# Sums of squares of the attention heads: by ScalarE's accumulator, head by head, in place of a VectorE reduction over eight heads

**Trace summary.** One profiled execution on the slowest core, in us unless ns is written; L12 is line 12 of the kernel. 1 busy time (PEld: TensorE's weight loads), 2 busy tenths in 40 slices (PEclk: granted clock), 3 DMA queues, 4 the chain that ended last, 5 costly groups with the idle time before them and its releaser, 6 DMA issues.

```text
span 497.8 us, 21888 instructions; the slowest of 8 cores (494.4 to 497.8 us)
## 1 busy us (share of the span) xinstructions
PE 447.9 (90%) x6496; PEld 339.5 (68%) x6496; DVE 428.4 (86%) x2537; ACT 275.6 (55%) x1239; POOL 323.5 (65%) x698
## 2 busy tenths in 40 slices
PE   0499999999999999999999999999999967699995
PEld 0498777766776677677767766776677645377774
DVE  2799999999999999999999999999999934799961
ACT  1456764565666566655665566566555432365651
POOL 1449884477877887877688678867885755023443
PEclk9999999555555555555555555555555569799999
DMA  7970000000020011001000200020002002514341
GB/s 160 335 271 3 3 4 4 23 5 3 4 66 3 3 25 46 2 4 45 24 3 4 55 15 3 3 68 2 5 3 67 3 2 66 165 66 149 113 164 65
DMA packets 10406, 25.56 MB, mean 51 GB/s; under 512 B 1712, under 2 KB 1712, under 8 KB 9904
## 3 DMA queue, kind: packets, MB, share of 16 engines
q1 hardware_dynamic: 9712, 23.60, 15.3%
q10 hardware_dynamic: 576, 0.56, 0.6%
HBM read 15.77 MB, written 8.39 MB: 49 GB/s over the span
## 4 chain that ended last, share of the span: by engine, by line
PE 44%; DVE 24%; issue 14%; POOL 8%; ACT 6%; DMA 2%; POOLq 1%; ACTq 0%; DVEq 0%
PE psum L537 17%; PE psum L525 12%; DVE tanh_delta L1071 5%; DVE stage_out L1029 5%; DVE psum L1048 5%; PE psum L643 5%; POOL pd_part L1338 3%; PE psum L600 3%; DMA bias_col<-bias_c 2%; PE psum L452 2%; ACT tanh_f L799 2%; POOL head_rms L1348 2%; ACT tanh_step L799 1%; PE psum L620 1%; DVE x_tile L1044 1%
## 5 line engine op out<-in xcount | busy, mean ns | idle before, releaser
L537 PE MATMUL psum<-tanh_delta,coup_hi 128*128 128x16 f16 x4096 | 151.6, 175 | 12.2 <-DVE tanh_delta L1071 5.3
L537 PEld LDWEIGHTS psum<-tanh_delta,coup_hi 128*128 128x128 f16 x4096 | 129.5, 105 | 25.4 <-DVE tanh_delta L1071 18.8
L799 ACT ACTIVATE tanh_f<-stage_out 128x32 f32<-128x32 f32 x384 | 71.8, 226 | 115.2 <-DVE stage_out L1029 114.7
L537 PEld LDWEIGHTS psum<-tanh_moved,coup_lo 128*128 128x128 f16 x1000 | 59.7, 123 | 74.5 <-issue 69.0
L1029 DVE TENSOR_TENSOR stage_out<-psum,known 128x32 f32<-128x32 f32 x512 | 82.7, 188 | 7.8 <-issue 1.3
L537 PE MATMUL psum<-tanh_moved,coup_lo 128*128 128x16 f16 x1000 | 75.2, 186 | 1.2 <-DVE stage_out L1029 0.7
L525 PE MATMUL psum<-wqkv_lo,xg_hi 128*128 128x512 f32 (+1 forms) x114 | 76.1, 697 | 0.0
L1338 POOL TENSOR_TENSOR pd_part<-p_part,drive 128x64 f32<-128x64 f32 x192 | 59.3, 323 | 23.6 <-ACT p_part L789 22.6
L525 PE MATMUL psum<-wqkv_hi,xg_lo 128*128 128x512 f32 (+1 forms) x125 | 73.8, 639 | 0.0
L525 PE MATMUL psum<-wqkv_hi,xg_hi 128*128 128x512 f32 (+1 forms) x132 | 73.0, 618 | 0.0
L1048 DVE SCALAR_TENSOR_TENSOR psum<-stage_out,psum 128x64 f32<-128x64 f32 x320 | 68.8, 222 | 1.6 <-issue 1.4
(11 more groups left out here) (147 smaller groups left out, 889.6 us busy)
## 6 DMA issues: line engine op xcount, KB each, us to landing
v_scratch<-v_row SPq DMA_DIRECT2D x16, 256.0 KB
x_all<-v_scratch SPq DMA_DIRECT2D x8, 512.0 KB, 4.2
wqkv_f<-w_qkv SPq DMA_DIRECT2D x1, 3072.0 KB, 26.0
x_all<-x_T SPq DMA_DIRECT2D x4, 512.0 KB, 25.7
wemb_f<-w_emb SPq DMA_DIRECT2D x1, 2048.0 KB, 16.6
x_scratch<-x_row SPq DMA_DIRECT2D x8, 256.0 KB
x_in<-x_scratch SPq DMA_DIRECT2D x8, 256.0 KB, 5.0
out<-wemb_f SPq DMA_DIRECT2D x8, 256.0 KB, 4.2
```

The costliest lines, as they stand in the source:

```text
L537: mm = pe.matmul(ps_chunk(chunk), w[:, k, chunk * P:(chunk + 1) * P], x[:, k, :], start=(anew and k == 0 and chunk % 2 == 0), stop=(k == C ...
L799: act.activation(tanh_of(n)[:, half], stage_in(n)[:, half], ACT.Tanh, scale=to_q[s]).then_inc(tanh_f32_ready, 1)
```

**Old kernel.**

- median of 3 runs: 498.71 us (498.65 to 499.66)
- profiled execution: 499.45 us, span of its slowest core 497.8 us
- TensorE matmul busy: 447.9 us, 90% of the span
- VectorE busy: 428.4 us, 86%
- ScalarE busy: 275.6 us, 55%
- GpSimd busy: 323.5 us, 65%
- chain that ended last: PE 44%, DVE 24%, issue 14%, POOL 8%, ACT 6%

**Computes.**

```python
def rk4_step(q, p, drive):            # four derivatives, each one needing the one before
    dq = q - q**3/3 - p + drive + tanh(q) @ coupling.T + bias
    dp = EPSILON * (q + ALPHA - BETA * p)
    ...
x = x + scan(rk4_step, (cond, cond), x)           # q after each of the steps
xn = rms_norm(x, g_norm) * (1 + scale) + shift    # scale, shift from cond @ W_emb + b_emb
q, k, v = heads(xn @ W_qkv)
q, k = rms_norm(q, g_q), rms_norm(k, g_k)         # over the 32 columns of each head
o = softmax(q @ k.T * d**-0.5) @ v
x = x + o + o @ W_out
```

**Change tried.** Each head has a Square of 32 columns of its own on ScalarE, whose accumulator writes the sum of the squares; 32 of these replace four Squares of 256 columns in each of the seven tiles. They are issued two or three to a slot, in slots 23 to 25, 27 to 29, 35 to 37 and 39 to 41. The four VectorE sums of a tile go, and with them the deferring of small operations in their slots. GpSimd's roots stay where they were and wait for eight heads each. The last tile keeps its sums on VectorE; only its semaphore counts change.

```diff
-        HEAD_SQ_AT, HEAD_SUM_AT, HEAD_ROOT_AT, HEAD_NORM_AT = [23, 25, 34, 38], [25, 29, 37, 41], [26, 30, 38, 42], [28, 32, 40, 44]
+        HEAD_ROOT_AT, HEAD_NORM_AT = [26, 30, 38, 42], [28, 32, 40, 44]
+        HEADS_AT = [23, 23, 24, 24, 24, 25, 25, 25, 27, 27, 28, 28, 28, 29, 29, 29,
+                    35, 35, 36, 36, 36, 37, 37, 37, 39, 39, 40, 40, 40, 41, 41, 41]
...
-                    for j in (j for j in range(4) if HEAD_SQ_AT[j] == i):
-                        square_heads(tile, j)
+                    for head in (head for head in range(2 * HEADS) if HEADS_AT[head] == i):
+                        sum_head(tile, head)
...
-            def square_heads(tile, j):
-
-                k = 4 * tile + j
-                act.wait_ge(qk_row_ready, k + 1)
-                if k >= 2:
-                    act.wait_ge(qk_sum_ready, k - 1)
-                act.activation(qk_sq[:, j % 2, :], qk_row[:, j * PIECE:(j + 1) * PIECE], ACT.Square).then_inc(qk_sq_ready, 1)
+            def sum_head(tile, head):
+
+                k = 2 * HEADS * tile + head
+                if head % 8 == 0:
+                    act.wait_ge(qk_row_ready, 4 * tile + head // 8 + 1)
+                    if tile:
+                        act.wait_ge(head_eps_ready, 4 * (tile - 1) + head // 8 + 1)
+                if k >= HEADS:
+                    act.wait_ge(qk_sum_ready, k - HEADS + 1)
+                act.activation(qk_sq[:, head // 8 % 2, head % 8 * D:(head % 8 + 1) * D], qk_row[:, head * D:(head + 1) * D], ACT.Square,
+                               accum_out=head_sum[:, head:head + 1]).then_inc(qk_sum_ready, 1)
...
-            def sum_heads(tile, j):
-
-                heads = slice(j * HEADS // 2, (j + 1) * HEADS // 2)
-                if tile:
-                    dve.wait_ge(head_eps_ready, 4 * (tile - 1) + j + 1)
-                dve.tensor_reduce(head_sum[:, heads], qk_sq[:, j % 2, :].rearrange("p (h d) -> p h d", d=D), AX.X,
-                                  ALU.add)._wait_ge(qk_sq_ready, 4 * tile + j + 1).then_inc(qk_sum_ready, 1)
...
             def stage1(t):
 
                 n = STAGES * t + 1
-                for tile, j in heads_at(n):
-                    sum_heads(tile, j)
-                if not heads_at(n):
-                    add_to(base[:, 1, :], q1[:, :], GAIN[1][0], pd_part[:, 1, :])._wait_ge(pd_ready, STAGES * t + 2).then_inc(base_ready, 1)
-                    add_to_p(t, 1)
+                add_to(base[:, 1, :], q1[:, :], GAIN[1][0], pd_part[:, 1, :])._wait_ge(pd_ready, STAGES * t + 2).then_inc(base_ready, 1)
+                add_to_p(t, 1)
                 background(n)
                 tanh_change(n, 0)
                 tanh_change(n, 1)
                 find_own(n)
-                if heads_at(n):
-                    add_to(base[:, 1, :], q1[:, :], GAIN[1][0], pd_part[:, 1, :])._wait_ge(pd_ready, STAGES * t + 2).then_inc(base_ready, 1)
-                else:
-                    start_base2(t)
+                start_base2(t)
                 find_known(n)
-                if heads_at(n):
-                    start_base2(t)
-                else:
-                    end_base2(t)
+                end_base2(t)
...
-                pool.wait_ge(qk_sum_ready, done + pieces)
+                pool.wait_ge(qk_sum_ready, 8 * (done + pieces))
```

More of the change, by code:

```diff
@@ L849, in _ @@
                 background(slot)
-            act.wait_ge(qk_sum_ready, 4 * LAST)
+            act.wait_ge(qk_sum_ready, 2 * HEADS * LAST)
             for k, part in enumerate((1, 0)):
                 if k:
-                    act.wait_ge(qk_sum_ready, 4 * LAST + 2)
+                    act.wait_ge(qk_sum_ready, 2 * HEADS * LAST + HEADS)
                 act.wait_ge(qk_row_ready, 4 * LAST + 2 * k + 2)
                 act.activation(qk_sq[:, :, :].rearrange("p k n -> p (k n)"), qk_row[:, part * N:(part + 1) * N],
-                               ACT.Square).then_inc(qk_sq_ready, 2)
+                               ACT.Square).then_inc(qk_sq_ready, 1)
             for half in range(2):
@@ L933, in background @@
                         mean_square(tile)
-            def heads_at(slot):
-                return [(tile, HEAD_SUM_AT.index(i)) for tile, i in at(slot) if i in HEAD_SUM_AT]
             def norm_heads(part):
@@ L982, in last_tile @@
                     dve.wait_ge(head_eps_ready, 4 * LAST)
-                    dve.wait_ge(qk_sq_ready, 4 * LAST + 2 * k + 2)
-                    dve.tensor_reduce(head_sum[:, heads], qk_sq[:, :, :].rearrange("p k (h d) -> p (k h) d", d=D), AX.X, ALU.add).then_inc(qk_sum_ready, 2)
+                    dve.wait_ge(qk_sq_ready, k + 1)
+                    dve.tensor_reduce(head_sum[:, heads], qk_sq[:, :, :].rearrange("p k (h d) -> p (k h) d", d=D), AX.X, ALU.add).then_inc(qk_sum_ready, HEADS)
                 norm_heads(1)
@@ L1141, in stage2 @@
                 n = STAGES * t + 2
-                heads = heads_at(n - 1)
-                if heads:
-                    end_base2(t)
                 add_to(base[:, 3, :], q1[:, :], GAIN[3][0], pd_part[:, 3, :])._wait_ge(pd_ready, STAGES * t + 4).then_inc(base3_step, 1)
-                if t and not heads:
+                if t:
                     add_x1(t - 1)
@@ L1153, in stage2 @@
                 find_known(n)
-                add_to_p(t, 1 if heads else 2)
+                add_to_p(t, 2)
             def stage3(t):
                 n = STAGES * t + 3
-                heads = heads_at(n - 2)
                 dve.wait_ge(input_ready, 2 * n)
                 add_to(base[:, 3, :], stage_out[1][:, :], GAIN[3][2], base[:, 3, :])._wait_ge(base3_step, 2 * t + 2).then_inc(base_ready, 1)
-                add_to_p(t, 2 if heads else 3)
+                add_to_p(t, 3)
                 background(n)
@@ L1166, in stage3 @@
                 find_own(n)
-                if heads:
-                    add_to_p(t, 3)
                 find_known(n)
-                if heads and t:
-                    add_x1(t - 1)
             def find_scale():
@@ L1223, in _ @@
                 background(slot)
-                for tile, j in heads_at(slot):
-                    sum_heads(tile, j)
             last_tile()
@@ L1353, in norm_heads @@
                 pool.wait_ge(head_rms_ready, 4 * tile + j + 1)
-                pool.wait_ge(qk_sq_ready, 4 * tile + j + 1)
+                pool.wait_ge(qk_sum_ready, 8 * (4 * tile + j + 1))
                 pool.tensor_tensor(row, row, head_rms[:, j * HEADS // 2:(j + 1) * HEADS // 2].unsqueeze(2).to_broadcast([P, HEADS // 2, D]),
```

**Estimate beforehand.** The recurrence was taken to set the pace, about 1.45 us a slot. Heads on ScalarE cost 16 us, VectorE's removed sums gain 3 us: net 13 us slower, about 511 us, range 502 to 522.

**Outcome.** The edit saved 0.8% of the run time.

The changed kernel takes 494.81 us (494.66 to 495.08, 4 runs) where the kernel before took 498.68 us in the same comparison: ratio 0.992, interval 0.9902 to 0.9937. It is faster by 0.8%; the forecast was 511 us. The span of the slowest core fell from 497.8 to 493.4 us. That core's mean granted TensorE clock was 0.667 before and 0.981 after, but that isn't the gain: before, cores 1 and 7 at 0.667 and 0.984 spanned 497.8 and 497.6 us, and after, cores 2 and 1 at 0.668 and 0.981 spanned 492.8 and 493.4.

A forecast was written before the change was run, and what follows sets the result against it.

The forecast's parts named there:

- 16 us for the heads on ScalarE: ScalarE, seven tiles: head work beyond the gaps ahead of the tanhs costs some 2.3 us a tile, 16 us in all.
- the gain on VectorE: VectorE, slots of the 28 sums of 0.41 us: their removal gains 0.1 us each, 3 us.
- The price of a head: ScalarE: a Square of 32 columns, about 0.15 us, and a partly overlapped accumulator read, estimated at 0.30 us (0.25 to 0.34).
- the mean gap ahead of a tanh: ScalarE: 115.2 us of waiting over 192 slots, 0.60 us a slot, against 0.8 us of heads in a mean slot.
- the full slot 27: ScalarE, slot 27: two drive copies of 0.87 us already reach the next tanh, so its two heads add 0.6 us.
- 0.7 given back: ScalarE: two of a tile's twelve slots lose a Square of 0.40 us, which gives back about 0.7 us.
- The way named as the strongest to the other side: Read hides almost wholly, a head under 0.2 us fits its gap, half of 28 x 0.35 us returns: 494 us; faster: 0.07.

**Why the prediction was wrong.**

The main cause of the faster time is that VectorE no longer defers small operations of the recurrence. With the heads on ScalarE and no sums on VectorE, but with the old deferring put back, the kernel took 500.1 us, against 495.7 for the changed kernel and 499.7 for the kernel before: 4.4 us, more than the whole gain of 4.0. (495.7 is worked out from the ratio of the first comparison and is good to about 0.9 us.) Of this the sums of p make most. p is the second state of the recurrence: VectorE adds to its sum in each stage, and GpSimd clips it at the end of a step and prepares the next step from it. With only p's sums deferred the kernel took 499.2 us. With only the base of the second stage deferred, an addition that the stage's `known` part needs (what of the next input needs no coupling product), it took 496.8 us, hardly clear of that doubt.

The forecast was a sum of two terms, 16 us for the heads on ScalarE less 3 us that VectorE gives back. Measured they are 8.1 and 12.1 us. Both failed, and by these numbers mending only one would still have given a slower kernel: 8.1 less 3, or 16 less 12.1.

- **The step that failed first: the gain on VectorE.** The prediction looked at the slots (a slot is one stage of the recurrence) of the 28 sums, put 0.1 us on each, and had 3 us. In those slots that is what came (2.5 us), but not from the sums, which lie in the time in which VectorE waits for tanh: with the deferring kept, 28 sums of the same size added 0.65 us (500.1 to 500.8). The slots were long because the deferred base stood right in front of `known`, 0.47 us from `own` (the other operand of `known`) to `known` in place of 0.27. What the prediction missed lies a step later: the last sum of p came behind the change of tanh, 0.5 us later, GpSimd clipped p later (it idled 54.0 us ahead of the clip before, 38.9 after, 45.8 with p's sums deferred again), and VectorE waited for GpSimd's part in the next step (it idled 3.7 us ahead of the additions that read this part before, 2.4 after, 6.6 with p's sums deferred again). "Most of that was bought by deferring small operations" was read as a saving; with the sums gone the deferring was the cost. Whether it had saved anything while there were sums isn't shown.
- **VectorE's whole share is larger than the gain.** With four Squares of 256 columns a tile on ScalarE, no sums and no deferring, the kernel took 487.6 us, 12.1 us below the kernel before, where 3 had been put.
- **The price of a head.** It was estimated at 0.30 us, with the read of the accumulator as good as in full (0.193 us in the row). The traces show 0.21 us from head to head: 0.12 for the Square and 0.09 for the read, which overlap with their neighbours alike.
- **What a head of a given price costs.** The prediction took the mean gap ahead of a tanh, 0.60 us, and counted as cost only what exceeds it in a mean slot. At 0.21 us a head that gives 2 us less than nothing over seven tiles (0.56 us in a mean slot, 0.42 in the full slot 27, and 0.7 given back), where 8.1 were measured; at 0.29 us it gives 14, where Squares of 128 columns measured 15.9 (503.5 less 487.6). So the step also failed where heads fit the mean gap. The mean was right (0.59 over the twelve slots before), but single gaps were not: in most tiles it was 0.50 us behind the work of slot 29, where three heads need 0.63, and 0.11 behind slot 27. And heads have a second way to the recurrence that the sum lacks: GpSimd waits for the last head of a piece before its root (12.6 us in all), clips p behind the root, and VectorE waits for it. Added up over the slots of the recurrence the heads cost 5.7 us by the traces, 3.2 in slots with a late tanh and 1.9 in two slots without a head, where VectorE waits for GpSimd. No run separates the two ways.
- **The heads' cost depends on what else holds the slot.** It is 8.1 us with VectorE relieved (487.6 to 495.7) and 1.0 us with sums and deferring kept (499.7 to 500.8).
- **What held:** background work on ScalarE delays the tanh behind it (three slots that each stand behind three heads, 30, 38 and 42 of a tile, grew by 1.3 us in all), and slot 27 had next to no gap. A head of 0.29 us did make the kernel slower than before, 503.5 us. The way named as the strongest to the other side, a head of under 0.2 us and half of VectorE's time back, gave 494 us, near the measured 494.8. Its direction was right, the nearness is luck: it put the heads at nothing and VectorE at 4.9 us, and the two errors cancel.

**What to carry to other kernels.**

When an operation leaves an in-order engine, look at what had been rearranged to make room for it: here the reorder that was left cost more than the operation, and in the next step on another engine. Follow each deferred result to its reader and ask when that reader could start. A reader's idle time by releaser (here GpSimd's ahead of its clip of p) says where to look and not what it costs: with the base alone deferred GpSimd idled as long as in the changed kernel, and in the fastest kernel, of 487.6 us, longer (42.7 us to 38.9). Price a chain of small instructions by start-to-start times of neighbours, not by durations, and hold it against the gap of each slot, not against the mean.

**What the runs showed of the hardware.**

The read of ScalarE's accumulator has a row of 187 ns but holds the engine for only 0.09 to 0.10 us in a chain of Squares, and the Square of 32 columns, 213 ns in its row, for 0.12. The Square of 128 columns has 293 ns in its row and holds it for 0.20. The Trainium skill, "ScalarE: Activation LUTs", section "What ACT_TABLE_LOAD costs", gives 186 ns plus 0.833 ns a column for an ACTIVATE with immediate scale and bias, and an overlap of about 93 ns between neighbours; for 32 and 128 columns that is an estimate of 213 and 293 ns, and the rows agree, as do 0.12 and 0.20 us from start to start with the overlap.

On VectorE `known`, which reads the base, started 0.32 us after the operation in front of it where that one wrote the base (198.27 to 198.59 in the kernel before, and 0.32 to 0.33 in all of its slots with a sum). It started 0.13 us after it where the base was older and another operation stood between (197.10 to 197.23 in the changed kernel). In the slots of the sums that difference stood on the way to the next stage's input.
